# A decoder layer on one core: head norm without the normaliser's reciprocal, its root on ScalarE, states subtracted in two parts, and a new order on all engines

## The chip, the core and the metric

The kernel runs on one core of a Trainium2 chip. A core has a matrix engine (TensorE, in rows PE, its weight loads PEld), VectorE (DVE), ScalarE (ACT), GpSimd (POOL), and SyncE (SP), which here issues all transfers. Each engine runs its own instructions strictly in order; between engines there are semaphores. Products land in PSUM, everything else lives in SBUF. The metric is the device time of one execution in microseconds, lower is better.

## The reference

Three residual blocks on x of 64 sequences, 64 positions, 128 features: a gated recurrence over the positions, an mLSTM attention of 4 heads of 32 features against a context of the same size, and a feed-forward with one shared and two routed experts of 512 hidden units. A layer norm stands in front of each. Of the second block, the part that the change touches:

```python
C = qk * D
sum_C_abs = jnp.abs(jnp.sum(C, axis=-1, keepdims=True))
normaliser = jnp.maximum(sum_C_abs, jnp.exp(-max_log_D))
C_norm = C / (normaliser + EPS)                     # EPS 1e-8
h = jnp.einsum('bhst,bhtd->bhsd', C_norm, vh)
mean = jnp.mean(h, axis=-1, keepdims=True)
var = jnp.mean((h - mean) ** 2, axis=-1, keepdims=True)
h_norm = (h - mean) / jnp.sqrt(var + LN_EPS)        # LN_EPS 1e-5
h_norm = h_norm * scale                             # scale = 1 + out_w
```

and of the first block, whose steps follow one another:

```python
s = jnp.tanh(state @ A.T + u_t)
s = gate_t * s + (1.0 - gate_t) * inp_t
```

## The kernel before

Positions are prepared in 8 chunks of 8 (layer norm, input, gate: the operations called prep, base and c2). The 64 steps of the recurrence run over all sequences at once; a step is a product on TensorE (step_mm, L835), a tanh on ScalarE (step_th, L621) and one instruction on VectorE (step_w, L1102). The rest runs in 8 groups of 16 sequences and 32 positions: groups 0 to 3 take the first half of the positions and so need steps 0 to 31, groups 4 to 7 need all steps.

A group passes through these operations, each on one engine: states (POOL, L491: the state is the difference of two stored tensors, 128x512), out_product (PE, L974), x1 with its statistics (DVE), the root of the layer norm (POOL, L471), q (DVE, L1075), q_turn and q_out (PE, ACT L717), gates (PE, L1002), softplus (ACT: Abs L725, Exp L727, Ln L729), scans (DVE, L1213 to L1228), bounce (SP: rows are stored to HBM and read back, broadcast, into the tile arg, L434 and L442), a_cols, mask (POOL, L569), arg (DVE, L1233), the exponential (ACT, L741), qk (PE, L1026), c_diag (DVE, L1242), pv (PE, L1038), the head norm, x2 with its statistics, a root on POOL again, x3, the turn of x3 (PE; ACT L706 and DVE L1173 split it in two parts), then 12 pairs l1 (three products, L910 to L912) and l2 (one, L921) with a relu on ScalarE between them (L693), and the output (y_out, y_turn, o, store).

The value columns are centred beforehand, so the mean of h is zero. The head norm of the kernel before runs like this: pv leaves the products and, as a 33rd column, their sum in PSUM (ps_att). DVE takes the larger of the sum and the floor (L1254), the larger of that and the negated sum (L1256), adds EPS (L1258), takes the reciprocal (L1260) and multiplies the 128x512 products by it into h_n (L1262). ScalarE squares h_n (L746), DVE sums by heads (L1266), POOL scales, adds LN_EPS (L469) and raises to the power -0.5 (L471), DVE multiplies (h_y, L1271), POOL multiplies by 1 + out_w (L576), DVE adds to x1 (x2, L1277).

The order on every engine is written out in a table PLAN: for each operation the slots at which its group, chunk or step comes. Each engine's program loops over the slots in turn and, within a slot, over its operations, so a slot number sets nothing but the order on each engine. `fill` is a product into ps_mix whose result nobody reads (L937). ScalarE holds one set of function tables at a time; a load of another set (ACT_TABLE_LOAD) is put in where the next function is not in the present set, and `table` loads by hand the set that has both Exp and Ln.

## Time and profile before

| | before |
|---|---|
| runs, median (lowest to highest) | 329.56 us (327.1 to 330.44) of 3 |
| the profiled execution | 330.47 us, span 328.7 us |
| mean granted clock of TensorE | 0.986 |
| busy: PE, PEld | 301.8 us (92%), 218.0 us (66%) |
| busy: DVE, ACT, POOL | 217.4 us (66%), 162.3 us (49%), 141.7 us (43%) |
| 12 l1 and l2 of 8 groups, first to last | 107.4 to 322.9 us |

The span runs from the first instruction's start to the last one's end; rows give starts from the start of the span. PE's busy time is modelled, since products overlap.

### The profile page before, as it was taken

The numbers are of one execution on the slowest core, as the hardware profiler recorded it, in microseconds if no ns is written. First come the engines' busy times: TensorE is split into PE (matmuls) and PEld (weight loads), VectorE is DVE, ScalarE is ACT, GpSimd is POOL, SyncE is SP. The second block draws the span as 40 slices with busy tenths as digits, with TensorE's granted clock in tenths as the row PEclk, the third lists the DMA queues.
The fourth block names the chain that finished last, engine by engine and source line by source line (L and its number), as shares of the span: only waits on it lengthen the run. The fifth ranks groups of instructions, "written<-read, shape, count | busy, mean of one in ns | idle before, by whom it ended". The sixth has DMA issues, their size and how long they took to land. (4 is left out here: it accounts for less than half of the span.)

```text
span 328.7 us, 6442 instructions
## 1 busy us (share of the span) xinstructions
PE 301.8 (92%) x2249; PEld 218.0 (66%) x2249; DVE 217.4 (66%) x669; ACT 162.3 (49%) x332; POOL 141.7 (43%) x151
## 2 busy tenths in 40 slices
PE   1769997989789999999998998999999999999993
PEld 1668886877768866776675666666666765765661
DVE  2554445785868886886678677698878768735100
ACT  2524444274664285367555634654535555344541
POOL 4632146717253285164527624743670454351300
PEclk9969999999999999999999999999999999999998
DMA  4911820107202102101210200030120012100001
GB/s 114 233 44 45 213 53 17 32 4 167 61 6 60 35 2 65 35 1 42 57 49 17 68 7 27 1 99 0 35 65 2 2 41 56 34 0 1 20 14 32
DMA packets 23969, 15.24 MB, mean 46 GB/s; under 512 B 2537, under 2 KB 21506, under 8 KB 23938
## 3 DMA queue, kind: packets, MB, share of 16 engines
q1 hardware_dynamic: 23938, 14.84, 17.8%
q8 instruction: 18, 0.29, 0.4%
q14 instruction: 13, 0.11, 0.1%
HBM read 12.67 MB, written 2.16 MB: 45 GB/s over the span
## 5 line engine op out<-in xcount | busy, mean ns | idle before, releaser
L921 PE MATMUL ps_l<-hid,w_sb 128*128 128x512 f32 x192 | 94.1, 598 | 0.0
L693 ACT ACTIVATE hid<-ps_l,bias_cols 128x512 f32<-128x512 f32 x96 | 65.0, 685 | 48.1 <-PE ps_l L912 41.9
L910 PE MATMUL ps_l<-x_hi,w_hi 128*128 128x512 f32 x96 | 55.0, 573 | 1.0 <-ACT hid L693 1.0
L921 PEld LDWEIGHTS ps_l<-hid,w_sb 128*128 128x128 f32 x192 | 34.2, 189 | 18.9 <-issue 12.5
L912 PE MATMUL ps_l<-x_hi,w_lo 128*128 128x512 f32 x96 | 37.9, 394 | 0.0
L911 PE MATMUL ps_l<-x_lo,w_hi 128*128 128x512 f32 x96 | 37.6, 391 | 0.0
L621 ACT ACTIVATE ps_pre<-ps_pre 128x64 f32<-128x64 f32 x64 | 13.4, 210 | 41.7 <-PE ps_pre L835 40.7
L1102 DVE SCALAR_TENSOR_TENSOR neg_tg<-neg_tg,ps_pre 128x64 f32<-128x64 f32 x64 | 13.9, 218 | 29.6 <-ACT ps_pre L621 29.4
L835 PEld LDWEIGHTS ps_pre<-neg_tg,a_neg 128*128 128x128 f32 x126 | 22.2, 198 | 12.4 <-DVE neg_tg L1102 9.5
L910 PEld LDWEIGHTS ps_l<-x_hi,w_hi 128*128 128x128 f32 x96 | 18.1, 189 | 13.4 <-issue 8.4
L835 PE MATMUL ps_pre<-neg_tg,a_neg 128*128 128x64 f32 x126 | 23.6, 270 | 3.6 <-DVE neg_tg L1102 2.9
L555 POOL TENSOR_TENSOR x_hi<-x_hi 128x512 fp32r<-128x512 f32 x8 | 10.3, 1286 | 35.3 <-DVE x_lo L1176 35.3
L911 PEld LDWEIGHTS ps_l<-x_lo,w_hi 128*128 128x128 f32 x96 | 18.2, 190 | 10.0 <-issue 8.6
L491 POOL TENSOR_TENSOR s_t<-c,neg_tg 128x512 f32<-128x512 f32 x8 | 15.9, 1993 | 20.5 <-PE ps_mix L974 14.2
L471 POOL TENSOR_TENSOR h_rstd<-h_ve,minus_half 128x16 f32<-128x16 f32 x8 | 23.5, 2932 | 0.7
L569 POOL TENSOR_TENSOR decay<-causal,a_cols 128x1024 f32<-128x1024 f32 x8 | 15.5, 1937 | 12.9 <-ACT a_cols L736 12.9
L912 PEld LDWEIGHTS ps_l<-x_hi,w_lo 128*128 128x128 f32 x96 | 18.0, 188 | 4.2
L1242 DVE SCALAR_TENSOR_TENSOR c_diag<-ps_att,decay 64x1024 f32<-64x1024 f32 x16 | 19.5, 1216 | 1.0 <-PE ps_att L1026 0.5
L937 PE MATMUL ps_mix<-w_nat,ident 128*128 128x256 f32 x64 | 19.3, 396 | 0.1
L469 POOL TENSOR_SCALAR var_g<-mv_g 128x4 f32<-128x4 f32 x16 | 3.7, 230 | 35.8 <-DVE mv_g L1070 35.2
L1187 DVE COPY q_heads<-q_t 32x512 f32<-32x512 f32 x32 | 18.0, 561 | 0.4
L471 POOL TENSOR_TENSOR rstd_g<-var_g,minus_half 128x4 f32<-128x4 f32 x16 | 17.5, 1094 | 1.3
(178 smaller groups left out, 590.5 us busy)
## 6 DMA issues: line engine op xcount, KB each, us to landing
arg<-row_scratch SPq DMA_DIRECT2D x16, 256.0 KB, 4.0
x_tb<-in_x SPq DMA_DIRECT2D x16, 128.0 KB, 3.0
ctx_nat<-in_ctx SPq DMA_DIRECT2D x8, 256.0 KB, 4.4
x_g<-in_x SPq DMA_DIRECT2D x32, 64.0 KB, 3.0
out_x<-x SPq DMA_DIRECT2D x32, 64.0 KB, 1.8
w_nat<-in_L_ffn_w SPq DMA_DIRECT2D x1, 512.0 KB, 7.0
row_scratch<-nm_rows SPq DMA_DIRECT2D x32, 2.0 KB
w_sb<-in_L_ffn_w SPq DMA_DIRECT2D x1, 512.0 KB, 4.1
```

What stands on the lines that cost most here:

```text
L471: pool.tensor_tensor(dst, ve, minus_half[:, 0:width], ALU.pow).then_inc(signal, 1)
L491: pool.tensor_tensor(s_t[:], c2[:, t0 + 1:t0 + SH + 1, b0:b0 + GB].rearrange("p t b -> p b t"), w2n[:, t0:t0 + SH, b0:b0 + GB].rearrange(" ...
L569: pool.tensor_tensor(decay[:], causal[:, h0:h0 + SH].unsqueeze(1).to_broadcast([P, 2 * R, SH]), a_cols[:, g % NBG].unsqueeze(2).to_broadca ...
L693: act.activation(hid[:, m % 3, :], ps_l1[k % 2][:], ACT.Relu, bias=bias_cols[:, k:k + 1]).then_inc(hid_ready, 1)
L835: pe.matmul(ps_pre[t // CT % 2][:, col:col + NB], a_neg[:], w2n[:, t - 1, :], start=False, stop=True, skip_group_check=True).then_inc(pre_ ...
L910: pe.matmul(ps_l1[k % 2][:], w1_hi[:, e, col:col + P], x3_hi[:, e, :], start=True, stop=False)
L911: pe.matmul(ps_l1[k % 2][:], w1_hi[:, e, col:col + P], x3_lo[:, e, :], start=False, stop=False)
L912: pe.matmul(ps_l1[k % 2][:], w1_lo[:, e, col:col + P], x3_hi[:, e, :], start=False, stop=True).then_inc(l1_done, 1)
L921: pe.matmul(ps_l2[:], w2_sb[:, k, :], hid[:, n % 3, :], start=(k == 0), stop=(k == NK - 1)).then_inc(l2_done, 1)
L937: pe.matmul(ps_mix[:, 0:2 * P], ident[:], w_nat[:, 0:2, :].rearrange("p n d -> p (n d)"), start=True, stop=True)
L1187: last = dve.tensor_copy(q_heads[r, :, h, :], q_t[r])
L1242: last = dve.scalar_tensor_tensor(c_diag[r, :, j, :], ps_att[r].rearrange("p a (c s) -> p (a c) s", s=SH), DH ** -0.5, decay[r], ALU.mult, ...
```

## The change

The head norm is computed on the products u as they stand, without dividing by the normaliser n: the root is taken of the sum of the squares of u plus 32 LN_EPS n^2 instead, which gives the same quotient. DVE keeps the two maxima, limits n to 1e18 and forms 32 LN_EPS n^2; ScalarE squares u straight from PSUM; DVE sums and adds the term; h_u is u times 1 + out_w, read from PSUM by DVE; ScalarE takes Ln and then Exp of -0.5 times it (h_rstd); DVE multiplies and adds. POOL has no part in it any more. The tile ow1_rows is twice as wide. qk of the next group, which overwrites ps_att, now waits for h_u.

States are subtracted in two instructions, positions 0 to 23 and 24 to 31 of a group's half, each with a semaphore of its own; the first needs the steps up to 24 (or 56) only. The table PLAN is new from end to end, also that of operations which are otherwise as they were. Core of the diff:

```diff
 PLAN = {
-    "states": (220, 233, 307, 474, 648, 693, 750, 844),
-    "h_rstd": (369, 482, 596, 700, 792, 882, 969, 1045),
-    "table": (761,),
+    "states1": (233, 248, 350, 539, 662, 755, 794, 910),
+    "states0": (191, 241, 346, 447, 554, 673, 765, 856),
+    "h_rstd": (384, 495, 608, 715, 810, 890, 988, 1061),
+    "h_u": (374, 491, 597, 712, 797, 889, 986, 1059),
+    "table": (266, 375, 607, 669),
...
-            def states(i):
+            def states(i, h):
                 b0, t0 = first_batch(i), SH * half(i)
-                pool.wait_ge(w_ready, t0 + SH)
-                pool.wait_ge(c2_ready, (t0 + SH) // CT)
+                lo, hi = ((0, SH - CT), (SH - CT, SH))[h]
+                pool.wait_ge(w_ready, t0 + hi)
+                pool.wait_ge(c2_ready, (t0 + hi) // CT)
                 if i >= 1:
                     pool.wait_ge(op_done, i)
...
-                for g in at("h_rstd", n):
-                    rstd(h_var[:], h_ve[:], h_rstd[:], h_var_ready, g + 1, R, 1.0 / DH, h_rstd_ready)
-                for g in at("h_out", n):
-                    pool.wait_ge(h_y_ready, g + 1)
...
                 for g in at("h_square", n):
-                    act.wait_ge(h_n_ready, g + 1)
+                    act.wait_ge(norm_ready, g + 1)
                     if g >= 1:
                         act.wait_ge(x2_ready, g)
-                    act.activation(h_y[:], h_n[:], ACT.Square).then_inc(h_sq_ready, 1)
+                    hp = ps_att[:, :, 0:2 * NH * (DH + 1)].rearrange("p a (g c) -> p a g c", c=DH + 1)
+                    act.activation(h_y[:].rearrange("p (a g) d -> p a g d", a=2), hp[:, :, :, 0:DH], ACT.Square).then_inc(h_sq_ready, 1)
+                for g in at("h_rstd", n):
+                    act.wait_ge(h_var_ready, g + 1)
+                    if g >= 1:
+                        act.wait_ge(x2_ready, g)
+                    then(act.activation(h_ln[:], h_var[:], ACT.Ln, scale=1.0 / DH))
+                    settle()
+                    act.activation(h_rstd[:], h_ln[:], ACT.Exp, scale=-0.5).then_inc(h_rstd_ready, 1)
...
-                    pe.wait_ge(s_ready, g + 1)
+                    pe.wait_ge(s_ready[0], g + 1)
+                    pe.wait_ge(s_ready[1], g + 1)
...
-                        pe.wait_ge(h_n_ready, g)
+                        pe.wait_ge(h_u_ready, g)
...
                     then(dve.tensor_tensor(nv[0], total, floor_exp[:].rearrange(two, a=2), ALU.max))
                     settle()
-                    then(dve.scalar_tensor_tensor(nv[1], total, -1.0, nv[0], ALU.mult, ALU.max))
-                    settle()
-                    then(dve.tensor_scalar(norm[:, 2], norm[:, 1], N_EPS, None, ALU.add))
-                    settle()
-                    then(dve.reciprocal(norm[:, 3], norm[:, 2]))
-                    settle()
-                    dve.tensor_tensor(h_n[:].rearrange("p (a g) d -> p a g d", a=2), hp[:, :, :, 0:DH],
-                                      nv[3].unsqueeze(3).to_broadcast([P, 2, 2 * NH, DH]), ALU.mult).then_inc(h_n_ready, 1)
+                    dve.scalar_tensor_tensor(nv[1], total, -1.0, nv[0], ALU.mult, ALU.max).then_inc(norm_ready, 1)
+                    dve.wait_ge(norm_ready, g + 1)
+                    then(dve.tensor_scalar(norm[:, 2], norm[:, 1], N_EPS, N_MAX, ALU.add, ALU.min))
+                    settle()
+                    then(dve.scalar_tensor_tensor(norm[:, 3], norm[:, 2], DH * LN_EPS, norm[:, 2], ALU.mult, ALU.mult))
                 for g in at("h_var", n):
                     dve.wait_ge(h_sq_ready, g + 1)
-                    dve.reduce_sum(h_var[:], h_y[:], AX_X).then_inc(h_var_ready, 1)
+                    if g >= 1:
+                        dve.wait_ge(h_rstd_ready, g)
+                    then(dve.reduce_sum(h_var[:], h_y[:], AX_X))
+                    settle()
+                    dve.tensor_tensor(h_var[:], h_var[:], norm[:, 3], ALU.add).then_inc(h_var_ready, 1)
+                for g in at("h_u", n):
...
-                    dve.tensor_tensor(h_y[:], h_n[:], h_rstd[:].unsqueeze(2).to_broadcast([P, R, DH]), ALU.mult).then_inc(h_y_ready, 1)
+                    dve.wait_ge(h_u_ready, g + 1)
+                    then(dve.tensor_tensor(h_y[:], h_u[:], h_rstd[:].unsqueeze(2).to_broadcast([P, R, DH]), ALU.mult))
```

The order on TensorE at the start, from the last products that make step 0's input up to step 3; x_tb and ctx_nat are turned by a product with ident, and the 128x64 products are steps 1, 2 and 3. Before:

```order
L870 MATMUL ps_pre<-inp,b_t 128x128 x2
L874 MATMUL ps_pre<-c,a_pos 128x128 x4
L754 MATMUL ps_l_0<-ident,x_tb 128x128 x4
L835 MATMUL ps_pre<-neg_tg,a_neg 128x64
L754 MATMUL ps_l_0<-ident,ctx_nat 128x128 x4
L835 MATMUL ps_pre<-neg_tg,a_neg 128x64
L798 MATMUL ps_l_1<-xn_t,w_in_t 128x256 x2
L835 MATMUL ps_pre<-neg_tg,a_neg 128x64
```

Of the change:

```order
L876 MATMUL ps_pre<-inp,b_t 128x128 x2
L880 MATMUL ps_pre<-c,a_pos 128x128 x4
L943 MATMUL ps_mix<-w_nat,ident 128x256 x14
L841 MATMUL ps_pre<-neg_tg,a_neg 128x64
L760 MATMUL ps_l_0<-ident,x_tb 128x128 x4
L943 MATMUL ps_mix<-w_nat,ident 128x256
L841 MATMUL ps_pre<-neg_tg,a_neg 128x64
L760 MATMUL ps_l_0<-ident,ctx_nat 128x128 x4
L841 MATMUL ps_pre<-neg_tg,a_neg 128x64
```

Fourteen fills stand between the input of step 0 and step 1, and the turn of chunk 1 now stands behind step 1.

The order on ScalarE around the head norm of group 0; h_y<- is the square, abs_f and ln_f are the softplus of group 1, xn_t a chunk's copy, ps_pre<-ps_pre a step's tanh. Before, from the softplus on (the root is on POOL):

```order
L725 ACTIVATE abs_f<-ps_mix,bias_cols 128x128
L727 ACTIVATE abs_f<-abs_f 128x128
L729 ACT_TABLE_LOAD
L729 ACTIVATE ln_f<-abs_f 128x128
L594 ACTIVATE xn_t<-ps_l_0 128x512
L746 ACTIVATE h_y<-h_n 128x512
L603 ACT_TABLE_LOAD
L603 ACTIVATE neg_tg<-ps_l,half_neg_bgate 128x512
```

Of the change, from the square to the root (h_ln, h_rstd) and the load that brings the tanh back:

```order
L745 ACTIVATE h_y<-ps_att 128x512
L715 ACTIVATE q_t<-ps_mix 128x512
L619 ACTIVATE ps_pre<-ps_pre 128x64
L656 ACT_TABLE_LOAD
L723 ACTIVATE abs_f<-ps_mix,bias_cols 128x128
L725 ACTIVATE abs_f<-abs_f 128x128
L727 ACTIVATE ln_f<-abs_f 128x128
L592 ACTIVATE xn_t<-ps_l_0 128x512
L677 ACTIVATE b_part<-bias_cols 128x1
L679 ACTIVATE b_sum<-b_part,bias_cols 128x1
L750 ACTIVATE h_ln<-h_var 128x16
L752 ACTIVATE h_rstd<-h_ln 128x16
```

q_out and the softplus of group 1 have moved behind the square of group 0, and the root stands behind both.

The order on POOL from the states of groups 0 and 1 to the first mask, in the change (24 and 8 are the positions of each part, 16 the sequences; w_lo is a part of the feed-forward weights; before, the three w_lo stood ahead of the states):

```order
L494 TENSOR_TENSOR s_t<-c,neg_tg 128x16x24
L494 TENSOR_TENSOR s_t<-c,neg_tg 128x16x8
L494 TENSOR_TENSOR s_t<-c,neg_tg 128x16x24
L494 TENSOR_TENSOR s_t<-c,neg_tg 128x16x8
L471 TENSOR_SCALAR var_g<-mv_g 128x4
L473 TENSOR_TENSOR rstd_g<-var_g,minus_half 128x4
L471 TENSOR_SCALAR var_tb<-mv_tb 128x4
L473 TENSOR_TENSOR rstd_tb<-var_tb,minus_half 128x4
L551 TENSOR_TENSOR w_lo<-w_nat,w_hi 128x512 x3
L573 TENSOR_TENSOR decay<-causal,a_cols 128x1024
```

Each group's states are two rows, and the three w_lo now stand between them and the mask of group 0.

## Rows read from the trace of the kernel before

**Rows 1.** By stretch: start:end, length; busy (count) of PE, PEld, DVE, ACT, POOL; clock, DMA

```profile
14.90:18.50 3.60, 0.00 (x0) 0.00 (x0) 3.60 (x5) 0.73 (x2) 2.96 (x3) 1.00 0.39 85
18.50:25.50 7.00, 6.47 (x27) 5.94 (x28) 3.69 (x21) 2.23 (x6) 1.22 (x2) 0.52 0.17 48
57.00:107.30 50.30, 45.71 (x439) 39.11 (x438) 39.63 (x132) 26.91 (x61) 23.21 (x20) 1.00 0.22 54
107.30:323.00 215.70, 211.89 (x1569) 141.39 (x1568) 150.29 (x424) 110.67 (x196) 94.97 (x78) 1.00 0.11 29
```

**Rows 2.** Timeline of the start: start, duration (us), engine, line, operation, tiles, idle before

```profile
14.15 4.36 DVE L1075 TENSOR_SCALAR x_tb<-x_tb,mv_tb,rstd_tb 128x128 f32<-128x128 f32 x4
...
15.90 1.82 POOL L534 MEMSET c_diag<- 128x2048 f32 x1
...
19.27 0.52 PE L835 MATMUL ps_pre<-neg_tg,a_neg 128*128 128x64 f32 x2
```

**Rows 3.** Timeline: two fills, one fill, one step's product (two passes each)

```profile
62.45 1.03 PE L937 MATMUL ps_mix<-w_nat,ident 128*128 128x256 f32 x4
...
75.01 0.60 PE L937 MATMUL ps_mix<-w_nat,ident 128*128 128x256 f32 x2
...
75.44 0.33 PE L835 MATMUL ps_pre<-neg_tg,a_neg 128*128 128x64 f32 x2
```

**Rows 4.** Timeline: VectorE's part of step 8 and of step 31

```profile
32.46 0.22 DVE L1102 SCALAR_TENSOR_TENSOR neg_tg<-neg_tg,ps_pre 128x64 f32<-128x64 f32 x1 [0.77 <-ACT ps_pre L621]
...
56.73 0.22 DVE L1102 SCALAR_TENSOR_TENSOR neg_tg<-neg_tg,ps_pre 128x64 f32<-128x64 f32 x1 [0.25 <-ACT ps_pre L621]
```

**Rows 5.** Timeline of group 0 from the states to the first c_diag

```profile
57.02 1.99 POOL L491 TENSOR_TENSOR s_t<-c,neg_tg 128x512 f32<-128x512 f32 x1 [1.50 <-DVE neg_tg L1102]
...
68.67 1.28 ACT L729 ACT_TABLE_LOAD   x1
...
72.18 0.23 DVE L1223 TENSOR_SCALAR nm_rows<-m_rows 128x128 f32<-128x128 f32 x1
...
80.75 1.22 DVE L1233 TENSOR_TENSOR decay<-decay,arg 128x1024 f32<-128x1024 f32 x1
81.89 3.08 DVE L1075 TENSOR_SCALAR q_nat<-x,mv_g,rstd_g 128x128 f32<-128x128 f32 x4
...
85.03 1.21 DVE L1242 SCALAR_TENSOR_TENSOR c_diag<-ps_att,decay 64x1024 f32<-64x1024 f32 x1
```

**Rows 6.** Timeline of group 0's head norm

```profile
89.83 0.17 DVE L1254 TENSOR_TENSOR norm<-ps_att,floor_exp 128x16 f32<-128x16 f32 x1 [0.72 <-PE ps_att L1038]
...
91.60 0.62 ACT L746 ACTIVATE h_y<-h_n 128x512 f32<-128x512 f32 x1
...
93.32 2.99 POOL L471 TENSOR_TENSOR h_rstd<-h_ve,minus_half 128x16 f32<-128x16 f32 x1
...
97.11 1.27 POOL L576 TENSOR_TENSOR h_y<-h_y,ow_rows 128x512 f32<-128x512 f32 x1 [0.80 <-DVE h_y L1271]
...
98.42 0.69 DVE L1277 TENSOR_TENSOR x<-x,h_y 128x512 f32<-128x512 f32 x1 [1.07 <-POOL h_y L576]
```

**Rows 7.** Timeline: first and last of group 1's softplus on ScalarE

```profile
87.98 0.38 ACT L725 ACTIVATE abs_f<-ps_mix,bias_cols 128x128 f32<-128x128 f32 x1
...
90.02 0.31 ACT L729 ACTIVATE ln_f<-abs_f 128x128 f32<-128x128 f32 x1
```

**Rows 8.** Timeline from group 0's x2 to the first l1

```profile
99.04 1.91 POOL L569 TENSOR_TENSOR decay<-causal,a_cols 128x1024 f32<-128x1024 f32 x1 [0.66 <-ACT a_cols L736]
...
104.55 1.97 PE L1026 MATMUL ps_att<-q_heads,ctx_t 128*64 128x128 f32 x32
...
105.12 0.69 DVE L1173 TENSOR_TENSOR x_lo<-ps_mix,x_hi 128x512 fp32r<-128x512 f32 x1 [0.22 <-ACT x_hi L706]
...
107.36 0.48 PE L910 MATMUL ps_l<-x_hi,w_hi 128*128 128x512 f32 x1
```

**Rows 9.** The page's costliest groups, the relus: busy, mean ns, idle before, releaser

```profile
L693 ACT ACTIVATE hid<-ps_l,bias_cols 128x512 f32<-128x512 f32 x96 | 65.0, 685 | 48.1 <-PE ps_l L912 41.9
```

194 lines of the change are left out of this document (99 added, 95 removed), and 78 rows, old and new, of the table PLAN.

## The prediction, made before the changed kernel ran

> **What bounds the kernel now.** Read the table of busy time by stretch first. From 107.3 us, where the first feed-forward product starts, to 323.0 us TensorE is busy for 211.89 of 215.70 us at full clock; no other engine passes 150.29 [rows 1]. That stretch is TensorE's work and little else: at most 3.8 us can be won inside it. Ahead of it TensorE is not the bound. In 57.0 to 107.3 its busy time is 45.71 of 50.30, but the fill products (matmuls whose result nobody reads) are in that sum, and between 14.9 and 18.5 us it does nothing; from 18.5 to 25.5 the granted clock is 0.52, the lower of its two levels, 1.2 GHz [rows 1]. So the second thing to read is the timeline up to 107.36 us, the first l1 [rows 8]: it is one chain, 32 steps of the recurrence (PE, ACT, DVE in turn) up to 56.95 [rows 4], then group 0's attention, head norm and second norm [rows 5, 6, 8]. Whatever that chain loses, the TensorE-bound stretch starts earlier. The order of TensorE's instructions puts the same matmuls ahead of the first l1 in both kernels, but for one out_product of group 2 (four matmuls) that now stands behind it and two more fills ahead; so what is left to do after the first l1 is the same work, and its 221.3 us (107.4 to 328.7) carry over. The forecast is therefore the first l1's new time plus 221.3.
>
> **The start, up to step 31: 1.5 us less.** The gap at 14.9 is DVE's: four TENSOR_SCALARs took 4.36 us, beside POOL's memset of 1.82, and step 0's product waits behind them; step 1 reaches TensorE at 19.27 [rows 2]. All of that code is unchanged. The new order puts 14 fills into the gap. Two fills took 1.03 us in the record and one took 0.60, so one more costs 0.43 [rows 3]; 14 take 6.0, from 14.9 to 20.9, which is 1.6 later than 19.27. In exchange TensorE has not been idle, so I expect no fall to the lower clock. Before, steps 1 to 8 went from 19.27 to 32.68, 13.4 us; the 23 steps from there to 56.95 took 1.055 each [rows 4]. In the new order about two products of 0.43 stand between two early steps, which with the step's own 0.33 [rows 3] makes 1.2; I take eight at 1.21, 9.7, so that step 8 ends at 30.6 instead of 32.7, and 23 steps at 1.08 (the first part of the states now shares POOL and DVE with them), 24.8: step 31 ends at 55.4, 1.5 earlier. Bounds: 1.6 later, if the clock falls all the same; 2.7 earlier, if the early steps too run at 1.055 and the later ones as before.
>
> **Group 0's chain from step 31 to l1: 6.0 us less (50.4 to 44.4).**
> States: the subtraction of 128x512 took 1.99 [rows 5]; three quarters of it now run before step 31, and a quarter, 0.50, behind it: 1.5 less. A second instruction each time costs POOL perhaps 0.1, hidden, since POOL loses the root and the product of eight head norms (2.99 and 1.27 each [rows 6], 34 us of its time in all).
> Softplus: the table load of 1.28 in front of Ln [rows 5] is now issued ahead of q_out, while ACT waits for group 0's q: 1.3 less. The negated maxima, ready at 72.41 (72.18 plus 0.23), come 2.8 earlier in all.
> The bounce through HBM is as it was: 72.41 to 80.75 where DVE adds arg [rows 5]. New on POOL are three w_lo subtractions ahead of the mask, each of the size of the 1.27 product [rows 6]; they fill most of that time. I charge 0.3; nothing if the mask is still done first, up to 2 if it is late.
> From arg to the first c_diag: 4.28 (80.75 to 85.03), because four TENSOR_SCALARs of q_nat took 3.08 in between [rows 5]. They move behind c_diag, two of another kind stay: 0.9 less; but then q_nat stands between c_diag and the head norm, 0.2 more.
> The head norm: 9.28 from 89.83 to the end of x2 at 99.11 [rows 6]. Gone from the path are POOL's root (2.99) and product (1.27), and DVE's reciprocal and product by it. Yet ACT's row order has q_out(1), a tanh, a table load, softplus(1), a copy of 128x512 and the two small b2 sums between the square and the root of group 0. Priced: the two maxima 0.38 and the square 0.69 with their gaps; then 0.62 for q_out as for the square, 0.22 for the tanh as for a step's DVE part [rows 4], softplus with its load 2.35 (87.98 to 90.33 [rows 7]), the copy 0.62, four small ones (b2, Ln, Exp) at most 0.31 each, 1.24, as Ln's 0.31; h_y and x2 0.74 each with the gap: 7.6, that is 1.7 less. DVE's sum, its added 16 columns and h_u lie under ACT's 5 us. Were that queue not there, 4.1 would do: 3.5 us more to be won, the far bound.
> Second norm: before, POOL's mask of 1.91 began at 99.04 and held up the variance [rows 8]; it now stands behind: 0.6 less. From x_lo (105.81) to l1 (107.36), 1.55 with an out_product and qk(1) in front [rows 8]: 0.5 less without the former (bounds 0 and 1.55).
> Sum: 2.8 + 0.9 + 1.7 + 0.6 + 0.5 less, 0.3 + 0.2 more: 6.0.
>
> Table loads: the built order has 10 where there were 12; the preloads are among them, and the one in front of softplus(1) is on the path above at 1.28. That is the whole of it: 87.98 plus 0.38, about 0.31 and 1.28 gives 89.95, and Ln begins at 90.02 [rows 5, 7]. The Trainium skill, "ScalarE: Activation LUTs", section "What ACT_TABLE_LOAD costs", adds a drain of about 1.38 us to each switch, which speaks against a root on this engine: by it the sum would be 1.4 longer. The trace has no room for that drain.
>
> **After the first l1: nothing.** Each later head norm is also some 3 to 5 us shorter, but TensorE works through another group's products meanwhile. Edits costed at nothing: ps_att is now held until h_u, some 0.7 to 2 us longer, and qk of the next group waits for it, but qk(1) came at 104.55 [rows 8], 13 us behind the square at 91.60 [rows 6]; q_out and the relus stand ahead of the root on ACT, whose 110.67 of 215.70 leave half its time [rows 1]. Bounds: 3.8 less (all of TensorE's idle time), or 4.8 more (one relu of 0.685 [rows 9] in front of each of seven roots, all of it passed on to TensorE).
>
> **Sum.** 1.5 + 6.0 = 7.5 less. The profiled execution took 330.47 us (span 328.7 and 1.8 around it), which gives 323.0; it lies 0.9 above the median of the three runs, 329.56, and on that the sum is 322.1. I say 322.
>
> **Rivals.**
> A. The clock falls anyway, or the fills only delay: step 1 comes 1.6 later and nothing is won, 3.1 worse than the forecast: 325. For it: the fills are pure cost if another wait follows at once. Against: before, the fall came straight behind the idle gap, and the later stretches shown are at 1.00 [rows 1].
> B. More is won: the later, shorter head norms also remove TensorE's 3.8 us of waits, or ACT reaches the root of group 0 earlier: 318. For it: 4.3 us of POOL's work (2.99 and 1.27 [rows 6]) leave each head norm's path. Against: the waits there are many and small.
> C. The time is handed back: group 1's scans are tied to softplus(1), which moves only as far as the root does, so relative to l1 its c_diag and pv come some 4 us later; if the products put between do not cover that, TensorE waits 4 to 6: 327, within 1%.
> D. Slower. The root now stands in ACT's one queue behind relus, and a relu waits for its l1 on TensorE (ACT's idle time ahead of the relus was 48.1 us [rows 9]). If x3 of the next group is late for that reason, TensorE stops. It decides from 1.1 us a group on (7.5 over seven groups); at 1.6 it ends at 333. For it: x_lo of a group ended within 2 us of its l1 in group 0 [rows 8], and one wait per group is enough. Against: POOL's root took 2.99 and the root's two small activations under 0.7, so there are over 2 us to lose first.
> E. That the change does not shorten the chain at all (DVE or the bounce decides, and ACT's queue eats the rest): 328 to 330.
>
> **How the numbers follow.** Chances: forecast 0.54 (own range 319 to 325), A 0.15, B 0.14, C 0.06, D 0.07, E 0.04. A measurement of this kernel, whose runs lie between 327.1 and 330.44, can hardly tell 1% (3.3 us) from no change. Faster by over 1% is below 326.3: nearly all of the forecast, B, and four fifths of A, about 0.79; within 1% takes the rest of A, C and E, 0.13; slower 0.08. The range leaves out D, E and the ends of B: 317 to 327.5.
>
> **What would show it.** Full clock from 18 to 26 us and step 1 near 20.9; step 31 done near 55.4; the first l1 near 99.9; states behind step 31 of 0.5; in group 0, 4 to 5 us between square and root on ACT; PE busy over 98% from the first l1 to the last l2, 215 to 216 us apart. A clock of 0.5 near 20, a first l1 after 103, or that distance over 219 would each break a step.

## The result: 325.35 us, a gain of 4.4 where 7.6 was forecast

The changed kernel takes 325.35 us (median of 20 runs, 324.37 to 327.92); the kernel before, run beside it, 329.73 (20 runs, 327.1 to 332.19). The ratio is 0.9898, with a 95% interval of 0.9873 to 0.9924: faster by about 1%. In means (326.0 against 329.8) the gain is smaller than in medians, since the median of the changed kernel lies among the faster of its runs. The forecast was 322.0.

The runs of the changed kernel stand at two levels, and the mean granted clock of TensorE tells them apart. Eleven took 324.37 to 325.64 at a mean clock of 0.999 or 1.0, eight took 327.39 to 327.92 at 0.986 to 0.988, and one 326.66 at 0.993. The kernel before hardly ever ran at full clock: of the 93 runs of it made beside the experiments, 91 lay between 0.976 and 0.994 (328.39 us at 0.989, 333.98 at 0.976), one at 0.995 (329.27) and one at 0.999 (327.31). The profiled execution of the changed kernel is one of the eight: 327.51 us, a span of 325.7.

The busy table by stretch of the changed kernel (start:end, length; then busy and count of PE, PEld, DVE, ACT, POOL; granted clock; DMA):

```profile
14.90:18.50 3.60, 3.60 (x21) 3.21 (x20) 3.12 (x5) 0.21 (x1) 3.51 (x4) 1.00 1.05 238
18.50:25.50 7.00, 6.82 (x44) 6.20 (x43) 2.94 (x16) 2.53 (x7) 3.41 (x5) 1.00 0.19 50
...
54.80:61.80 7.00, 6.20 (x23) 5.28 (x23) 3.10 (x12) 1.48 (x4) 1.59 (x2) 0.51 0.48 146
61.80:104.30 42.50, 38.37 (x389) 32.28 (x387) 32.22 (x113) 25.55 (x59) 19.79 (x20) 1.00 0.19 46
104.30:320.10 215.80, 212.11 (x1574) 141.30 (x1574) 155.83 (x442) 111.18 (x211) 67.09 (x63) 1.00 0.12 30
```

Beside [rows 1]: TensorE is no longer idle from 14.9 to 18.5, and the clock stays at 1.00 up to 25.5 where it was 0.52. But a fall to the lower level now stands at 54.8 to 61.8, in the last steps of the first half of the recurrence and in group 0's states. The last stretch, first l1 to last l2, is 215.80 long with 212.11 of TensorE's work in it, where [rows 1] has 215.70 and 211.89.

The timeline up to the first l1 (start, duration, engine, line, operation, tiles, idle time before and what ended it), with the rows that answer to [rows 2, 4, 5, 6, 8]:

```profile
15.24 6.21 PE L943 MATMUL ps_mix<-w_nat,ident 128*128 128x256 f32 x28
...
19.83 0.49 DVE L1070 BATCH_NORM_STATS2 bn_tb<-x_tb 128x6 f32<-128x128 f32 x2 [1.82 <-DMA x_tb<-in_x]
...
21.29 0.33 PE L841 MATMUL ps_pre<-neg_tg,a_neg 128*128 128x64 f32 x2
...
56.88 0.22 DVE L1109 SCALAR_TENSOR_TENSOR neg_tg<-neg_tg,ps_pre 128x64 f32<-128x64 f32 x1 [1.65 <-ACT ps_pre L619]
...
57.18 0.63 POOL L494 TENSOR_TENSOR s_t<-c,neg_tg 128x128 f32<-128x128 f32 x1 [7.60 <-DVE neg_tg L1109]
...
64.69 1.28 ACT L656 ACT_TABLE_LOAD   x1
...
70.94 0.23 DVE L1230 TENSOR_SCALAR nm_rows<-m_rows 128x128 f32<-128x128 f32 x1
...
72.89 2.53 POOL L551 TENSOR_TENSOR w_lo<-w_nat,w_hi 128x512 fp32r<-128x512 f32 x2 [7.20 <-ACT w_hi L682]
...
76.28 1.26 POOL L551 TENSOR_TENSOR w_lo<-w_nat,w_hi 128x512 fp32r<-128x512 f32 x1 [0.87 <-ACT w_hi L682]
...
77.50 1.91 POOL L573 TENSOR_TENSOR decay<-causal,a_cols 128x1024 f32<-128x1024 f32 x1
...
80.28 0.22 DVE L1109 SCALAR_TENSOR_TENSOR neg_tg<-neg_tg,ps_pre 128x64 f32<-128x64 f32 x1 [1.52 <-ACT ps_pre L619]
80.42 1.22 DVE L1240 TENSOR_TENSOR decay<-decay,arg 128x1024 f32<-128x1024 f32 x1
...
81.56 1.77 DVE L1102 SCALAR_TENSOR_TENSOR c<-neg_tg,inp 128x512 f32<-128x512 f32 x1
...
83.91 1.21 DVE L1249 SCALAR_TENSOR_TENSOR c_diag<-ps_att,decay 64x1024 f32<-64x1024 f32 x1
...
88.52 0.17 DVE L1261 TENSOR_TENSOR norm<-ps_att,floor_exp 128x16 f32<-128x16 f32 x1 [0.26 <-PE ps_att L1045]
...
90.49 1.28 ACT L656 ACT_TABLE_LOAD   x1
...
93.96 0.22 ACT L752 ACTIVATE h_rstd<-h_ln 128x16 f32<-128x16 f32 x1
...
94.88 0.29 DVE L1235 TENSOR_TENSOR nmc_rows<-nm_rows,cs_rows 128x128 f32<-128x128 f32 x1
95.08 0.68 DVE L1287 TENSOR_TENSOR h_y<-h_u,h_rstd 128x512 f32<-128x512 f32 x1
95.80 0.69 DVE L1293 TENSOR_TENSOR x<-x,h_y 128x512 f32<-128x512 f32 x1
...
97.91 0.69 POOL L471 TENSOR_SCALAR var_g<-mv_g 128x4 f32<-128x4 f32 x1 [11.37 <-DVE mv_g L1077]
...
102.94 0.69 DVE L1180 TENSOR_TENSOR x_lo<-ps_mix,x_hi 128x512 fp32r<-128x512 f32 x1 [1.80 <-ACT x_hi L704]
...
104.38 0.48 PE L916 MATMUL ps_l<-x_hi,w_hi 128*128 128x512 f32 x1
```

Step 31 ends at 57.10 (56.95 before), and the first l1 starts at 104.38 (107.36 before). So 3.0 us of the span were won ahead of the first l1, all of it between step 31 and l1 (50.4 to 47.3), and nothing behind it. The larger part of the gain came where the forecast put it, behind step 31; the 1.5 us ahead of step 31 did not come. The forecast had the first l1 at 99.9.

### The profile page after: what moved, and what is told of

It is laid out like the page before. It is cut to its first block, busy times and chain, and to the rows that moved or that the text cites. A ratio compares the mean times of both kernels' runs of the same rounds, so it can differ in the third digit from the quotient of the medians.

```text
span 325.7 us, 6478 instructions
## 1 busy us (share of the span) xinstructions
PE 303.5 (93%) x2253; PEld 218.8 (67%) x2253; DVE 217.6 (67%) x677; ACT 162.1 (50%) x346; POOL 109.7 (34%) x135
## 3 DMA queue, kind: packets, MB, share of 16 engines
q1 hardware_dynamic: 23938, 14.84, 18.2%
## 4 chain that ended last, share of the span: by engine, by line
PE 82%; DVE 9%; ACT 3%; issue 2%; DMA 1%; POOL 0%; SPq 0%; DVEq 0%; POOLq 0%
PE ps_l L927 24%; PE ps_l L916 7%; PE ps_l L918 6%; PE ps_l L917 6%; PE ps_att L1033 5%; PE ps_mix L760 5%; PE ps_pre L841 4%; PE ps_att L1045 4%; PE ps_mix L943 3%; PE ps_mix L981 3%; DVE q_nat L1082 2%; PE ps_mix L1009 2%; PE ps_l L804 2%; PE ps_l L791 2%; DVE c_diag L1249 2%
## 5 line engine op out<-in xcount | busy, mean ns | idle before, releaser
L916 PE MATMUL ps_l<-x_hi,w_hi 128*128 128x512 f32 x96 | 52.8, 550 | 0.0
L619 ACT ACTIVATE ps_pre<-ps_pre 128x64 f32<-128x64 f32 x64 | 13.4, 210 | 40.6 <-PE ps_pre L841 39.5
L841 PEld LDWEIGHTS ps_pre<-neg_tg,a_neg 128*128 128x128 f32 x126 | 21.2, 191 | 10.4 <-DVE neg_tg L1109 7.3
L494 POOL TENSOR_TENSOR s_t<-c,neg_tg 128x384 f32<-128x384 f32 (+1 forms) x16 | 17.9, 1125 | 30.1 <-PE ps_mix L981 19.1
L841 PE MATMUL ps_pre<-neg_tg,a_neg 128*128 128x64 f32 x126 | 22.9, 264 | 2.9 <-DVE neg_tg L1109 2.5
L471 POOL TENSOR_SCALAR var_g<-mv_g 128x4 f32<-128x4 f32 x16 | 5.0, 315 | 59.5 <-DVE mv_g L1077 59.2
L917 PEld LDWEIGHTS ps_l<-x_lo,w_hi 128*128 128x128 f32 x96 | 18.2, 190 | 9.0 <-issue 7.4
L1169 DVE TENSOR_TENSOR x<-ps_mix,x 128x512 f32<-128x512 f32 x8 | 5.5, 691 | 21.7 <-PE ps_mix L760 21.6
L1045 PEld LDWEIGHTS ps_att<-v_ones,c_diag 128*64 128x64 f32 x512 | 15.6, 138 | 5.4 <-DVE c_diag L1249 4.6
L943 PE MATMUL ps_mix<-w_nat,ident 128*128 128x256 f32 x68 | 17.8, 391 | 1.3 <-DVE g_i L1204 1.3
L1045 PE MATMUL ps_att<-v_ones,c_diag 128*64 128x33 f32 x512 | 16.5, 224 | 1.3 <-DVE c_diag L1249 1.3
```

Of the source, the lines that this page charges most:

```text
L494: pool.tensor_tensor(s_t[:, :, lo:hi], c2[:, t0 + lo + 1:t0 + hi + 1, b0:b0 + GB].rearrange("p t b -> p b t"), w2n[:, t0 + lo:t0 + hi, b0: ...
L841: pe.matmul(ps_pre[t // CT % 2][:, col:col + NB], a_neg[:], w2n[:, t - 1, :], start=False, stop=True, skip_group_check=True).then_inc(pre_ ...
L916: pe.matmul(ps_l1[k % 2][:], w1_hi[:, e, col:col + P], x3_hi[:, e, :], start=True, stop=False)
L917: pe.matmul(ps_l1[k % 2][:], w1_hi[:, e, col:col + P], x3_lo[:, e, :], start=False, stop=False)
L943: pe.matmul(ps_mix[:, 0:2 * P], ident[:], w_nat[:, 0:2, :].rearrange("p n d -> p (n d)"), start=True, stop=True)
L1045: last = pe.matmul(ps_att[S * b:S * b + S, m // 2, col:col + DH + 1], c_diag[:, R * b + NH * m + h].rearrange("p j s -> p (j s)"), v_ones[ ...
```

## The experiments

The kernels of the experiments are named e1 to e18, as in the table. Slots in the diffs are those of the changed kernel's table; a fraction stands between two slots, and `+` adds. Line numbers in the rows are each kernel's own. The last four columns are of the profiled execution, in us: where step 31 ends on DVE, where the first l1 starts, their distance, and first l1 to last l2.

| kernel | median (lowest to highest) | ratio to before, 95% interval | mean clocks of the runs | step 31 | first l1 | distance | l1 to l2 |
|---|---|---|---|---|---|---|---|
| before | 329.73 (327.1 to 332.19) | | see above | 56.9 | 107.4 | 50.4 | 215.5 |
| changed | 325.35 (324.37 to 327.92) | 0.9873 to 0.9924 | 11 at 0.999 or 1.0, 9 at 0.986 to 0.993 | 57.1 | 104.4 | 47.3 | 215.6 |
| e1 | 327.60 (327.01 to 328.62) | 0.9918 to 0.9965 | 0.993 to 0.998 | 57.6 | 103.5 | 45.9 | 217.0 |
| e2 | 330.45 (329.23 to 332.78) | 0.9991 to 1.005 | 9 at 0.996 or more, 3 at 0.988 to 0.991 | 56.8 | 107.1 | 50.4 | 215.5 |
| e3 | 326.64 (324.57 to 327.6) | 0.9859 to 0.9924 | 0.982 to 0.994 | 57.0 | 103.1 | 46.0 | 215.6 |
| e4 | 334.86 (331.89 to 337.27) | 1.0088 to 1.0216 | 0.969 to 0.986 | 56.3 | 108.7 | 52.4 | 215.6 |
| e5 | 333.06 (332.49 to 335.48) | 1.0068 to 1.0166 | 0.977 to 0.987 | 56.3 | 110.5 | 54.2 | 215.5 |
| e6 | 326.71 (325.78 to 330.26) | 0.9893 to 0.9964 | 9 at 0.997 or more, 3 at 0.983 to 0.987 | 56.0 | 102.9 | 46.9 | 215.4 |
| e7 | 325.46 (324.62 to 327.51) | 0.9833 to 0.9931 | 5 at 0.996 or more, 1 at 0.993 | 57.1 | 103.1 | 45.9 | 215.6 |
| e8 | 345.74 (344.88 to 347.77) | 1.0446 to 1.0563 | 0.969 to 0.981 | 56.6 | 104.8 | 48.2 | 233.5 |
| e9 | 327.35 (326.38 to 329.53) | 0.9887 to 0.9942 | 10 at 0.995 or more, 2 at 0.990 | 55.6 | 101.5 | 45.9 | 217.5 |
| e10 | 327.52 (327.0 to 327.94) | 0.9895 to 0.9964 | 0.996 to 0.999 | 56.3 | 104.0 | 47.8 | 215.5 |
| e11 | 324.98 (324.46 to 325.36) | 0.9801 to 0.9872 | 0.996 to 1.0 | 56.6 | 102.1 | 45.6 | 215.5 |
| e12 | 324.31 (323.55 to 325.38) | 0.9785 to 0.9861 | 4 at 0.996 or 0.997, 2 at 0.993 | 54.5 | 100.4 | 45.9 | 215.6 |
| e13 | 325.08 (324.22 to 325.56) | 0.9809 to 0.9872 | 0.992 to 0.997 | 55.1 | 102.2 | 47.1 | 215.4 |
| e14 | 324.86 (324.38 to 326.01) | 0.9816 to 0.9877 | 0.993 to 0.999 | 54.8 | 101.6 | 46.8 | 215.5 |
| e15 | 327.58 (325.24 to 329.37) | 0.9879 to 0.9945 | 0.977 to 0.994 | 55.1 | 104.8 | 49.7 | 215.4 |
| e16 | 323.79 (322.94 to 325.5) | 0.9811 to 0.9901 | 5 at 0.995 or more, 1 at 0.993 | 55.3 | 100.8 | 45.6 | 215.4 |
| e17 | 324.54 (323.51 to 325.96) | 0.9831 to 0.9933 | 0.992 to 0.999 | 55.0 | 100.9 | 45.9 | 215.4 |
| e18 | 325.44 (324.74 to 327.29) | 0.9883 to 0.9958 | 0.993 to 1.0 | 55.3 | 102.5 | 47.3 | 217.1 |

Kernels with the same order up to step 31 end that step at 55.6 to 57.1 (e7, e9, e11, e10); the loads of x come at other moments in each execution. So distances are compared, not times of day, where the question is what lies behind step 31.

### The start and the clock: e1, e2, e3

e1 puts fills back where the new order took them out (of the 15 fills that stood between the products of steps 8 and 32 before, six are left):

```diff
 # fill
+181.5, 187.5, 192.5, 197.5, 202.5, 208.5, 208.6, 211.5, 211.6, 215.5, 220.5, 226.5
```

> The changed kernel with 12 more fill products, one or two beside most of the steps 21 to 31 (they read what the other fills read, and nobody reads their result). Clock theory: the changed kernel loses about 2.7 us in those runs in which the granted clock falls to 0.5 near 55 us, and it falls because the steps 8 to 31 kept only 6 of the 15 fills they had before. Then no stretch of 0.5 shows before the tail, every run has a mean clock of 0.999 or more, and all runs lie at 324.2 to 325.5, with none at 327. Queue theory: the shortfall is all in waits of group 0's chain (the mask behind w_lo, the root behind softplus on ACT) and the clock falls or not for another reason: runs at both 324.7 and 327.5 as without the fills. Third case: 12 fills of 0.43 us delay the steps they stand beside, 5 us of TensorE's time, of which some reaches the chain: 326 to 329 in all runs at full clock.

e2 is the kernel before with the early fills alone, e3 the changed kernel without them:

```diff
 # e2, on the kernel before: fill
+fourteen slots between step_mm 0 (slot 0) and step_mm 1 (slot 14)
 # e3, on the changed kernel: fill
-11, 13, 14, 16, 17, 19, 20, 21, 22, 23, 24, 25, 26, 27
```

> The kernel before, with nothing changed but 14 more fills between step 0 and step 1. The prediction's start term: no fall to the lower clock near 19 us, step 1 some 2 us later, step 8 done at 30.3 to 30.6 instead of 32.7, and since the steps 9 to 31 keep their 15 fills and their pace of 1.055, step 31 ends near 54.6 instead of 56.95, 2.3 earlier: profiled span near 326.4, median 327.4. If the fills only delay: 331.3. If the late fall of the changed kernel comes from the 14 early fills and not from the missing later ones, this kernel too shows a 0.5 near 55 us and a loss of some 2.7: 330.

> The changed kernel without its 14 fills ahead of step 1. Clock theory: TensorE is idle from 14.9 to about 18.5 as before, the clock falls to 0.5 at about 19, step 1 comes 2.0 us earlier and step 8 ends at 32.7 instead of 30.3: 2.4 us longer than the changed kernel at full clock, 327.1; and if the clock falls again near 55 us, 329.8. If the start fills bring nothing: 324.7 to 325.4, with step 8 near 30.5.

The busy tables by stretch of e2 (first two lines) and of e3:

```profile
14.90:21.30 6.40, 6.40 (x34) 5.63 (x32) 4.90 (x13) 0.74 (x2) 4.11 (x5) 1.00 0.28 56
21.30:25.50 4.20, 3.59 (x29) 3.38 (x28) 1.61 (x8) 2.23 (x6) 0.07 (x1) 1.00 0.26 74
...
56.80:107.10 50.30, 45.76 (x440) 39.16 (x439) 39.59 (x132) 26.91 (x61) 23.28 (x20) 1.00 0.23 54
```

```profile
14.90:18.50 3.60, 0.55 (x5) 0.55 (x6) 2.99 (x5) 0.29 (x2) 3.51 (x4) 1.00 1.05 255
18.50:26.00 7.50, 6.44 (x28) 5.58 (x27) 3.56 (x18) 2.45 (x7) 3.27 (x5) 0.55 0.16 42
```

The fills do what was expected of them to the clock: 1.00 in e2, 0.55 without them in e3. They do not pay. In e2 step 1 goes out at 21.74 instead of 19.27, 2.5 later; steps 1 to 8 then take 10.8 instead of 13.4, 2.6 less. So step 8 ends at 32.5, where it ended at 32.68 at half clock [rows 2, 4], and the kernel is as fast as before (ratio 1.002). In e3 step 8 ends at 30.8 in spite of the fall, in the changed kernel with fourteen fills at 30.3. So the two microseconds that step 8 gained came from the new order of the chunks' work, and not from the fills. (About one of them lies ahead of step 1: step 0's part on DVE ends at 17.9 in e3 and 18.0 in the changed kernel, at 19.0 before and in e2; over all traces of the new order it ends between 15.1 and 19.7.) The expectation for e3 of 2.4 us longer fell, since its best runs, 324.57 to 325.02 at 0.990 to 0.994, stand beside the changed kernel's 324.7. Fourteen fills cost as much as the fall that they prevent.

In e1 no run shows the level of 0.986 to 0.988, but all lie at 327 to 328.6: the third case. Steps 24, 26, 27 and 31, which had other matmuls beside them, took 1.5 or 1.6 us each where 1.1 is the pace without the new fills; steps 28 and 29, with nothing but two fills, took 1.09 instead of 0.99. Steps 9 to 31 took 28.2 in all, against 26.2 in e3, whose clock held there too. Its profiled execution has another fall, from 113.7 to 117.1, behind the first l1.

### Fills beside steps 27 and 28, and fewer at the start: e7, e12, e17

```diff
 # e7: fill
+208.4, 208.6 (beside step 27), 211.4, 211.6 (beside step 28)
 # e12: e7, and of the 14 early fills only the first 8
-22, 23, 24, 25, 26, 27
 # e17: e7, and only the first 5
-19, 20, 21, 22, 23, 24, 25, 26, 27
```

> The changed kernel with 4 more fills, two each beside steps 27 and 28, which have nothing else on TensorE (in the run with 12 more fills these two steps kept their pace of 1.1 us with two fills each, while steps that had other matmuls too went from 1.1 to 1.5). If TensorE's near idleness in steps 26 to 29 is what lets the clock fall near 55 us: no run with a mean clock of 0.986 to 0.988, step 31 at 56.0 to 56.3, and all runs at 324.4 to 325.2. If four fills are too few: again two levels, 324.7 and 327.5, in shares like 11 to 8.

> The changed kernel with the four fills beside steps 27 and 28 and 8 instead of 14 fills ahead of step 1. If the fills ahead of step 1 delay it one for one: step 1 comes 2.4 us earlier than behind 14 fills, limited by the idle time that then opens; and if 8 fills (3.5 us) still keep the clock up, 323 to 324 at full clock, better than the changed kernel. If the clock falls near 19 as it does without fills: 324.6 to 326.2, as without any. If step 1 is not what steps 5 to 31 wait for (the loads of x and the work of DVE ahead of steps 8 and 9 decide): 324.6 at full clock, no gain either way.

> As the run with 8 start fills and the four fills beside steps 27 and 28, with 5 start fills. If each fill ahead of step 1 still delays it by 0.43: step 1 comes 1.3 us earlier, near 19, and the kernel takes 322.5 to 323.3 at full clock. If DVE's part of step 0, near 18.2, is what step 1 waits for, with 8 fills ending at 18.7 to 19.5: at most 0.7 better, 323.2 to 324. If 5 fills leave TensorE idle long enough for the clock to fall near 19: a mean clock of 0.982 to 0.990 and 324.6 to 326.2, as without any.

TensorE's rows of the changed kernel just before its clock fell at 54.8, the products of steps 27 to 30 and what stood between:

```profile
51.43 0.33 PE L841 MATMUL ps_pre<-neg_tg,a_neg 128*128 128x64 f32 x2
52.32 0.43 PE L841 MATMUL ps_pre<-neg_tg,a_neg 128*128 128x64 f32 x2 [0.55 <-DVE neg_tg L1109]
53.30 0.43 PE L841 MATMUL ps_pre<-neg_tg,a_neg 128*128 128x64 f32 x2 [0.55 <-DVE neg_tg L1109]
53.58 0.65 PE L824 MATMUL ps_pre<-inp,b_t 128*128 128x256 f32 x2
54.29 0.43 PE L841 MATMUL ps_pre<-neg_tg,a_neg 128*128 128x64 f32 x2
```

That is what the engine did: single products of a step, 0.55 us idle before two of them. With two fills each in those two gaps (e7) none of six runs showed the level of 0.986 to 0.988, against eight of twenty; and five of the six took 324.62 to 326.24 at 0.996 and more. In e9, e10 and e11 below, which share these four fills, it is the same: of 31 runs of the four kernels none is at that level, and three are at 0.990 or 0.993; nor is any of the 42 runs of e12 to e14 and e16 to e18. So these fills hold the clock there. They cost 0.1 us in each of steps 28 and 29 (1.09 instead of 0.99).

The start of e12 on TensorE, and its row of the busy table for the stretch in which TensorE used to be idle:

```profile
15.08 3.62 PE L943 MATMUL ps_mix<-w_nat,ident 128*128 128x256 f32 x16
18.53 0.33 PE L841 MATMUL ps_pre<-neg_tg,a_neg 128*128 128x64 f32 x2
```

```profile
14.90:18.50 3.60, 3.60 (x20) 3.21 (x19) 3.34 (x5) 0.21 (x1) 3.51 (x4) 1.00 1.05 254
```

The eight fills end at 18.7, hardly behind step 0's part on DVE (18.2); step 1 goes out at 18.53 instead of 21.29, the clock stays at 1.00, and step 31 ends at 54.5. At 324.31 us (ratio 0.9823, 0.9785 to 0.9861) e12 is better than both kernels; its interval lies below the changed kernel's. With five (e17) nothing more is won: step 1 goes out at 19.02, right behind step 0's part on DVE (18.95), step 31 ends at 55.0, and three of six runs lie at 0.992 or 0.993. So some six of the fourteen fills were pure delay. At step 31 it is 2.6 us between e7 and e12, which happens to be six times 0.43; but the kernels with fourteen fills and the four new ones end that step anywhere from 55.6 to 57.1, those with eight from 54.5 to 55.3, and with eight step 1 can wait for step 0 instead (e14, e15, e16: 0.08 behind it). The times give about 1.2: e7's five runs at 0.996 and more average 325.3, e12's four 324.1.

### Norm and order apart: e4, e8

e4 has the new norm in the order of before, e8 the old norm in the new order.

```diff
 # e4: the table of before; h_rstd's slots now on ACT, h_out gone
+"h_u": right behind h_var (365.3, ...), "table": ahead of softplus(1) to (4)
+"states0" just ahead of "states1" = the old slots of "states"
 # e8: the head norm's code of before in the changed kernel's table
+"h_rstd" on POOL at its slots, "h_out": h_y + 0.5
```

> The new head norm alone (no division, root as Ln and Exp on ACT, weight folded into h_u) in the order of the kernel before: root at the place where POOL's stood, h_u right behind the sum of squares, states unsplit, no fills moved; the log/exp table is loaded ahead of softplus in groups 1 to 4. Group 0's square and root have nothing between them on ACT here. Queue theory: of the head norm's 9.28 us some 3.5 go, not the 1.3 that went in the changed kernel, because there q_out, a table load, softplus and b2 of group 1 stood between square and root: the first l1 near 104.0 to 104.5 and 326.5 us. If the rest of the head norm (DVE's scans of group 1 ahead of h_y, the variance behind POOL's mask) holds x2 anyway: at most 1.3 less, 328.5. If the later groups' roots on ACT, behind relus in the old order, stop TensorE: 331 or more.

> The changed kernel's order, with its split states and fills, but the head norm as it was before: division on DVE, root and product by the weight on POOL (at the places of the new root and right behind h_y). If the new norm itself carries the gain of the head norm: POOL's root ends near 95 and its product near 98, x2 ends at 98.5 instead of 96.5, and the kernel is 2 us slower than the changed one, 326.7 at full clock and 329.5 at the lower one. If the order alone carries what was won: 324.7 and 327.5 as the changed kernel. If the old norm also disturbs the later groups (POOL's 34 us of work): 329 or more at full clock.

Neither the norm nor the order gained anything without the other. In e4, on DVE and POOL:

```profile
93.60 0.68 DVE L1279 TENSOR_TENSOR h_u<-ps_att,ow_rows 128x512 f32<-128x512 f32 x1
...
97.50 0.68 DVE L1287 TENSOR_TENSOR h_y<-h_u,h_rstd 128x512 f32<-128x512 f32 x1
...
100.38 1.91 POOL L573 TENSOR_TENSOR decay<-causal,a_cols 128x1024 f32<-128x1024 f32 x1 [17.01 <-ACT a_cols L734]
...
102.66 1.08 POOL L473 TENSOR_TENSOR rstd_g<-var_g,minus_half 128x4 f32<-128x4 f32 x1
```

The root ends at 94.2, 2.1 us earlier than POOL's at 96.31 [rows 6]. But h_y stands behind the whole of group 1's scans on DVE and starts at 97.50; x2 starts 8.2 behind the first maximum (8.6 before), and then POOL's mask of group 1 stands ahead of the second variance, whose root ends at 103.74. The first l1 comes 52.4 behind step 31, and 331.89 us is the best run. (A fall of the clock from 84.9 to 88.3 in the profiled run has its part in that: from c_diag to the norm's first maximum it took 6.4 us, where 4.8 were needed before. Without it the distance would be about the old one, no shorter. All six runs have a low mean clock, 0.969 to 0.986.)

e8's busy table, up to the first l1 and from there:

```profile
56.60:104.80 48.20, 41.37 (x403) 34.41 (x403) 34.98 (x122) 25.54 (x58) 25.96 (x24) 1.00 0.24 62
104.80:338.20 233.40, 217.94 (x1574) 143.48 (x1573) 158.40 (x435) 108.75 (x196) 98.12 (x84) 0.98 0.11 27
```

In group 0 the old norm costs what was expected, 2.2 us (48.2 against 45.9 in e7). In the seven other groups it costs 17.9: the stretch from l1 to the last l2 is 233.40 long, 217.94 of it busy. TensorE's idle time there is 15.5 us instead of 3.7; those 11.8 are waits, since the new order leaves so little time between a group's pv and its l1. The other 6 are slower products: the clock fell from 194.2 to 197.7 and from 310.2 to 317.2, and all six runs lie at 0.969 to 0.981. So "after the first l1: nothing" does not mean that the norm is free there; the new order has spent the time that it saves.

### Group 0's states: e9, e14

```diff
 # e9: e7, and "states0": the slots of "states1" - 0.3
 # e14: e12, and for group 0 alone
-lo, hi = ((0, SH - CT), (SH - CT, SH))[h]
+if i == 0 and h == 0: return
+lo, hi = (0, SH) if i == 0 else ((0, SH - CT), (SH - CT, SH))[h]
```

> The changed kernel with the four fills beside steps 27 and 28, and the states taken in one piece again in time: both parts of each group's subtraction stand next to each other, where the second part stood. Chain theory (what is late after step 31 is late at the first l1): group 0's states end 1.5 us later, x1, q, the negated maxima and the first l1 come 1.0 to 1.5 later, at 104.3, and the kernel takes 325.9 to 326.3 at full clock. Queue theory (the first l1 is held by steps 40 to 45 and by group 1's chain in front of it on TensorE, group 0's chain has slack): the first l1 moves by less than 0.5, 324.7 to 325.2.

> The run with 8 start fills and the four fills beside steps 27 and 28, with group 0's states taken in one subtraction of 128x512 behind step 31, as before; the other groups keep two parts. Prediction's term: 1.5 us from step 31 to x1 and to the negated maxima (x1 starts 3.4 behind step 31 instead of 1.9 to 2.0). Chain theory: the first l1 comes 1.5 later, 325.1 to 326.0. TensorE theory: part of it is lost in the fills and waits between, the first l1 comes 0.5 to 1.0 later.

e9 missed its aim: nothing else stands on POOL ahead of group 0's second part, so the first part ran as soon as step 23 was done all the same, and the distance is 45.9. What it shows instead is 217.5 behind the first l1: in the later groups the early place of the first part is worth 1.9 us. e14 hits it:

```profile
54.88 1.92 POOL L496 TENSOR_TENSOR s_t<-c,neg_tg 128x512 f32<-128x512 f32 x1 [10.36 <-DVE neg_tg L1112]
...
55.26 2.09 DVE L1105 SCALAR_TENSOR_TENSOR c<-neg_tg,inp 128x512 f32<-128x512 f32 x1
58.05 0.69 DVE L1161 TENSOR_TENSOR x<-ps_mix,x_g 128x512 f32<-128x512 f32 x1 [0.70 <-PE ps_mix L984]
```

x1 starts 3.25 behind step 31's end, against 1.98 in e12, and the first l1 comes 46.8 behind it, against 45.9. The split is worth 1.3 at x1 and 0.9 at l1 (forecast: 1.5 at both).

### Group 0's decay: e6, e11, e16

```diff
 # all three: w_lo(0) and w_lo(2) behind the mask (315) on POOL
-"w_lo" 305, 309
+"w_lo" 316.5, 316.7
 # e11 on e7, e16 on e12: arg(0) 331 to 329.7, decay_exp(0) 338 to 334.5
 # e6, on the changed kernel: arg(0) 324.5, decay_exp(0) 328.5,
 #   c_diag(0) 331.2 and 331.4, pv(0) 347.5
```

> The changed kernel with group 0's decay pulled forward: two of three w_lo subtractions stand behind the mask on POOL, arg ahead of step 37 on DVE, its exponential ahead of step 37's tanh on ACT, both c_diag ahead of prep_c2(5) and pv ahead of base_a(5). Queue theory: the mask ends at 77.3 instead of 79.4, arg starts at 78 instead of 80.4, c_diag ends 2 to 3 us earlier, and so do the head norm and the first l1: 322 to 322.5 at full clock, 324.7 to 325.3 at the lower one. Rival: the loads of arg land only near 79 to 80 (they were issued at 73.4 and took 4 us and more), then arg is at most 1 us earlier: 323.7 at full clock. Work theory: TensorE only trades where it waits: 324.5 at full clock.

> The changed kernel with the four fills beside steps 27 and 28, two of three w_lo behind the mask on POOL, and arg ahead of step 37 on DVE with its exponential ahead of step 38's tanh; c_diag and pv stay where they are. Chain theory: the mask is done 3.7 us earlier (74.4 in the run where it was moved before), arg 1.5 to 2 us earlier, c_diag by as much unless prep_c2(5) and step 38 hold it, the first l1 up to 1.5 earlier: 323.2 to 324. Queue theory: c_diag stands behind prep_c2(5), step 38 and x_tb's norm on DVE, so it comes at most 0.5 earlier: 324.3 to 325.

> The run with 8 start fills and the four fills beside steps 27 and 28, and group 0's mask ahead of two of the three w_lo, arg ahead of step 37 and its exponential ahead of step 38's tanh. If the two edits add: the first l1 45.5 us behind step 31 as in the run with the mask alone (45.9 without), step 31 near 54.5 to 55.2, 323.1 to 324.1 at a mean clock of 0.996 and more. If TensorE's own order decides: no difference to 323.6 to 324.5.

The mask did come 2.5 us earlier in all three (it starts 16.5 behind step 31 instead of 19.0), and little of it arrives. In e16, the two w_lo behind the mask, arg and c_diag:

```profile
73.64 2.51 POOL L551 TENSOR_TENSOR w_lo<-w_nat,w_hi 128x512 fp32r<-128x512 f32 x2
...
75.47 1.76 DVE L1240 TENSOR_TENSOR decay<-decay,arg 128x1024 f32<-128x1024 f32 x1
...
80.36 2.45 DVE L1249 SCALAR_TENSOR_TENSOR c_diag<-ps_att,decay 64x1024 f32<-64x1024 f32 x2
```

arg starts 20.2 behind step 31 instead of 22.0 (in e11 0.26 us behind the landing of its last load, at 76.55, which is the next bound) but takes 1.76 instead of 1.22, beside the w_lo that now stand there, and c_diag starts 25.1 behind instead of 25.4: prep_c2(5), step 38 and a chunk's norm stand in between. The distance is 45.56 in e11 and e16 against 45.91 in e7 and 45.90 in e12: 0.35 won. In e6, c_diag came 2.1 earlier and pv too, but DVE's step 39 stands ahead of the norm, and its product stood behind base_a(5) on TensorE: the norm started 31.2 behind step 31, against 30.1 in e7.

### Group 0's root: e5, e10, e18

```diff
 # e10 (on e7) and e18 (on e12): table(1) 371.3, h_rstd(0) 371.7, h_u(0) 372.5,
 #   h_y(0) 379.3, x2(0) and its statistics 379.4 to 379.7, x3(0) 409.2, 409.4
 # e10 also: step 45 behind x3_turn(0), step 46's product behind that
 # e18 also: step_w(42) 379.8, ahead of the scans of group 1
 # e5, on the changed kernel: table(1) 355.5, h_rstd(0) 369.5, h_u, h_y, x2 behind h_var;
 #   steps 40 and 41 behind softplus(1)
```

> The changed kernel with group 0's head norm pulled together: on ACT the table is loaded before the square, and the root stands right behind the square, ahead of q_out(1), two tanhs and softplus(1); on DVE h_u, h_y, x2 and its statistics stand right behind the sum of squares, ahead of the scans of group 1; steps 40 and 41 move behind softplus(1). Queue theory (the 7.97 us of the head norm are ACT's and DVE's order): x2 ends at 92.5 to 93 instead of 96.5, and since the same matmuls stand ahead of it the first l1 comes some 3 us earlier: 321.7 where the clock stays up, 324.5 where it falls near 55 us. Rival, work theory (what counts is the real work that TensorE gets through before the first l1, not when x2 is ready): TensorE stands idle at step 41 instead, x3's transposes wait for group 1's a_cols as before, the first l1 comes at most 1 us earlier, 324 to 325.5 at full clock; or group 1, now later, hands it back: 326 or more.

> The changed kernel with the four fills beside steps 27 and 28 and a milder form of the earlier root: no step of the recurrence is held back for it. On ACT the root stands behind tanh 41 and the table load, ahead of softplus(1); on DVE h_y, x2 and its statistics stand ahead of the scans of group 1, x3 ahead of step 44; on TensorE x3's transposes stand ahead of step 45. Chain theory: x2 ends at 93 to 93.5 instead of 95.2 (at full clock), x3's transposes come 2 us earlier and the first l1 at 101 to 101.5: 322.7 to 323.2 at full clock. Queue theory: group 1's scans come 2 us later, a_cols(1) stands ahead of x3's transposes on TensorE and takes the gain back: 324.3 to 325.5. If the pace of steps 45 on or group 1's attention is hit: 326 or more.

> The run with 8 start fills and the four fills beside steps 27 and 28, with group 0's root ahead of softplus(1) on ACT, and h_y, x2, its statistics and step 42 ahead of the scans of group 1 on DVE, x3 ahead of step 44; TensorE's order is untouched. Chain theory: x2 ends 35.9 us behind step 31 instead of 38.0, x3 is ready 1.5 to 2 us earlier, the first l1 44 to 44.5 behind step 31 instead of 45.9, 322.2 to 323. TensorE theory: x2 and x3 are early, and x3's transposes wait for their turn behind step 45 and a_cols(1): first l1 at 45.6 to 46.2, 323.6 to 324.5. If the later scans of group 1 hold a_cols(1) up: 46.5 or more, 324.5 to 326.

All three bring x2 forward, by 3.9 us in e5 (it starts 33.5 behind step 31; 37.3 in e7) and by 2.0 in e10 and e18, and none brings the first l1 forward. e5 says little: holding steps 40 and 41 back put steps 42 to 45, which TensorE runs ahead of x3's transposes, to the back as well, and its clock fell from 91.7 to 101.9. But it does show the norm by itself: from the first maximum to the end of x2 it took 4.10 us (86.33 to 90.43). In e10 the steps 45 to 47 then stand between x3's transposes (100.20) and l1 (104.03), the last of them after 0.55 us of waiting. e18 leaves TensorE's order alone and shows what holds x3. DVE in it, and DVE in e7, over the 12.5 us from the norm's first maximum to the end of x3:

```profile
85.30:97.80 12.50, 9.62 (x82) 7.63 (x82) 11.36 (x41) 9.05 (x21) 1.46 (x2) 1.00 0.01 2
```

```profile
87.20:99.70 12.50, 10.85 (x96) 8.88 (x97) 11.47 (x42) 9.49 (x24) 1.87 (x2) 1.00 0.15 44
```

DVE (the third pair) is busy for 11.36 and 11.47 of 12.5 us. The same work of group 1, of the chunks and of the steps lies between the norm and x3 in both, only in another sequence, and x3 ends 42.4 behind step 31 where it ended 42.6 behind. What x3 needs is ready 2.5 us earlier, and x3 does not start: in e18 the second norm's root on POOL ends at 94.22, x3 starts on DVE at 96.62, and DVE has no gap in between (group 1's scans, step 43, a product of c2 and two copies).

```profile
93.09 1.13 POOL L473 TENSOR_TENSOR rstd_g<-var_g,minus_half 128x4 f32<-128x4 f32 x1
...
96.62 1.11 DVE L1082 TENSOR_SCALAR x<-x,mv_g,rstd_g 128x128 f32<-128x128 f32 x4
```

Then the rows of TensorE in e18:

```profile
97.92 0.43 PE L841 MATMUL ps_pre<-neg_tg,a_neg 128*128 128x64 f32 x2 [1.03 <-DVE neg_tg L1109]
...
99.71 0.60 PE L760 MATMUL ps_mix<-ident,x 128*128 128x128 f32 x4
```

Step 45's product waited 1.03 us for step 44, whose part on DVE now stands behind x3, and x3's transposes wait for their turn behind it: they start 44.4 behind step 31, 43.1 in e7. An order that puts x3 ahead of the c2 product and the copies was not run. (e18's 217.1 behind the first l1 holds a fall of the clock from 112.8 to 116.2.)

### Fills behind step 31: e13, e15

```diff
 # e13, on e12: fill
-381, 383
 # e15, on e12: fill
-316, 318, 321, 328, 334, 336, 339, 341, 352, 381, 383
```

> The run with 8 start fills and the four fills beside steps 27 and 28, without the two fills that stand ahead of prep_gate1(6) on TensorE. They write the bank of the gates' product, so the first of them waits until DVE has read it: at full clock TensorE stood still 1.3 us for it and then spent 1.1 on the two, at 90.2 to 92.7, and from there to the first l1 it had hardly a gap. TensorE theory (its own queue sets the first l1): the products behind start up to 2.4 us earlier, and the first l1 comes 44 to 45 us behind step 31 instead of 45.9: 322.4 to 323.5 at the mean clock of 0.996 (323.6 to 324.5 with the two fills). Chain theory (x2 and x3 of group 0 set it): nothing changes, 323.6 to 324.5. Clock: if the clock falls for want of them near 92 us, 1.3 us or more is lost.

> The run with 8 start fills and the four fills beside steps 27 and 28, without any of the eleven fills between a_cols_out(0) and h_y(0) (4.7 us of TensorE's time between 76 and 93 us). TensorE theory: the fills stand in front of real products, which come earlier; first l1 43 to 45 us behind step 31, 321 to 323 at full clock. Chain theory: they lie in time in which TensorE would wait anyway, 323.6 to 324.5. Clock: without them TensorE is idle for some microseconds near 78 to 84, the clock falls to 0.5 there, and 1.3 to 2.7 us is lost: 325 to 327.

Neither brought the first l1 nearer. In e13 five of six runs lie at 0.992 to 0.994, its one run at 0.997 took 324.22 (e12: 323.55 to 324.49), and its profile has a clock of 0.51 from 94.0 to 97.5. In e15 the clock was 0.50 from 83.0 to 89.8 and 0.51 from 96.6 to 100.1, and the distance 49.7. So the fills behind step 31 hold the clock. That they cost nothing is shown by the one run of e13 alone; in e15 arg started 1.0 us earlier without them (20.99 behind step 31), c_diag 0.25 earlier, and then the falls hid the rest.

## Why the prediction was right or wrong, point by point

**What failed, in the prediction's own terms.** Steps 9 to 31 at "1.08 each" took 1.14 (26.2 us, not 24.8) where the clock held. The way from the negated maxima to arg became 0.8 longer, not 0.3. The second norm became 0.4 longer, not 0.6 shorter. And for a fall of the clock near 55 us, which eight of twenty runs have, the sum had no term. The mechanism (one chain ahead of a stretch that carries over) was right; these sizes were not.

**Start, forecast 1.5 less, measured 0.15 more in the profiled run.** Step 1 at 20.9 (measured 21.3), full clock to 26 and step 8 at 30.6 (measured 30.3) came as said, but for another reason, as e2 and e3 show: the fills cost as much as the fall that they prevented. Two terms were wrong. Fourteen fills were costed as worth their time; beyond the eighth they only delay (e12: step 31 at 54.5). And steps 8 to 31 at "1.08 each, 24.8" took 26.8: 26.2 in kernels whose clock held there (e7, e3, e12), since steps 9, 14 and 15 took 1.5 to 2.0 us with other work ahead of them in the queues, and 0.6 more in the profiled run, where the clock fell.

**The clock.** The prediction looked for a fall near 20 and not for the one that the same change brought: it had counted fills ahead of step 1 and not the nine taken out between steps 8 and 32. Where the clock holds the changed kernel takes 324.7, where it falls 327.5, in eight runs of twenty. Of these 2.8 us the traces show 2.0 beside e7: 0.6 up to step 31 and 1.4 behind it. Where the other 0.8 lies is open, since no execution of the changed kernel with the clock held was traced.

**Group 0's chain, forecast 6.0 less, measured 3.1 less with the fall and 4.5 at full clock (e7).** Of e7: the negated maxima came 2.7 earlier relative to step 31 (forecast 2.8; in the profiled run 1.4, most of the rest is the half clock: out_product took 1.91 us in it and 1.10 in e7). From there to arg it is 0.8 longer (forecast 0.3). The third w_lo waited for its w_hi on ACT until 76.28 in the profiled run, so the mask stood until 79.4, 3 us later than before. Yet arg waited last for something else: it starts at 80.42, 1.0 behind the mask, right behind step 37's part on DVE (80.28). In e15, where step 37 comes earlier, arg starts at the mask's end. Nor was it the bounce alone that set arg before: there it stood behind a product of c2 at 80.15, 4.3 us behind the mask. From arg to c_diag 0.8 less (0.9). From c_diag to the norm 0.2 less (0.2 more). Head norm 7.97 instead of 9.28, 1.3 less (1.7): between square and root on ACT it is 4.1, as forecast, but h_y starts 0.9 behind the root (95.08 against 94.18), since group 1's scans stand ahead of it on DVE. From x2 to x_lo 0.4 more, where 0.6 less was forecast: the mask did leave, but step 42 and prep_c2(6) stand there now, POOL's variance took 0.69 where it takes 0.20 alone, and x3's transposes, ready at 101.0, wait until 101.5 for a chunk's products ahead of them. From x_lo to l1 0.8 less (0.5).

**The head norm's far bound, "without that queue 4.1 would do".** The 4.1 was right (4.10 in e5), but it was not the only queue. ACT's order did hold the root, as said (94.18 instead of the 91 that the square would allow); e18 takes that away and nothing arrives, because DVE, with 11.47 of 12.50 us busy from the norm to x3 (e7), gives the time to other work. The prediction read ACT's row order and took DVE's work to lie under it. Whether another order on DVE and TensorE could collect the 2 us is not shown.

**After the first l1: nothing.** Right: 215.5 before and 215.6 now, and 215.4 to 215.6 in every kernel that kept the new norm, the new order behind the first l1 and the clock. e8 and e9 show what holds it there: the short norm (17.9 us in e8, 6 of it two falls of the clock) and the early first part of the states (1.9). The count of what stands ahead of the first l1 was nearly right: four more fills, not two (68 passes of fills against 60), and step 48's product, too, now stands behind.

**The rivals.** A, with 325, gave the time, and half of its mechanism: the fills delay as much as they save. The clock fell, too, but elsewhere, and part of the miss lies in the chain, so that the number fits is partly luck. B did not come: TensorE's idle time behind the first l1 is 3.7 us, 3.8 before [rows 1]. C and D, group 1 handing the time back and the root behind relus, did not happen: the distance from the first l1 to the last l2 did not move.

**The sum of the miss, 3.35 us.** At full clock the first l1 would lie near 101.6 (the profiled 104.4 less the 2.8 between the two levels), 1.7 behind the forecast 99.9. The chain has 1.5 of them (45.9 for 44.4), so the start would have 0.2; that is an estimate from run times, and single traces scatter more (step 31 at 55.6 to 57.1 in e7 and e9 to e11). The mixture of clock levels adds 0.65 (325.35 less 324.7). The last 1.0 is the step that took 323.0 for the profiled execution down to 322: that the execution profiled before lay 0.9 above a median of three had nothing to do with the work that carries over.

**What stays open.** Between step 31 and the first l1 TensorE is idle for as long as before: in e2, which has the old order at full clock, 45.76 of 50.30 are busy, in e7 41.19 of 46.00 (idle 4.5 and 4.8). The distance shrank with TensorE's 4.6 us of work in it:

```profile
57.10:103.10 46.00, 41.19 (x403) 34.42 (x403) 35.05 (x123) 25.82 (x60) 21.40 (x21) 1.00 0.23 64
```

(440 matmul records there in e2, 403 in e7: ten passes of fills, eight of an out_product and one step's two, which now stand behind the first l1, the rest chunk work moved ahead of step 31.) Whether that work or group 0's chain is what set it cannot be told from these runs: making the chain longer moved l1 by nearly as much (e14), making it shorter moved l1 by 0.35 at most (e11, e16; e18 not at all).

## What to carry to other kernels

Before a chain is credited with a microsecond, look at how busy every engine on it is over the stretch that is to shrink: where one has over nine tenths of it filled with other groups' work, an operation that ends sooner only changes places in that queue. When an order moves work that keeps TensorE's clock up, list where it was taken from as well as where it went. A new operation and the order made for it are one change: each alone made this kernel slower, by 1.5% and by 5%, and the clock fell in every run of both.

## What the runs showed of the hardware

**VectorE and GpSimd hold each other up.** c2's product (128x512, two operands in SBUF) takes 0.69 us alone and took 1.77 from 81.56 in the changed kernel, 2.09 from 55.26 in e14: both times it ended 0.55 behind the end of a GpSimd subtraction or sum that had begun before it (80.77 + 2.01, 54.88 + 1.92). The other way round, GpSimd's variance took 0.69 at 97.91 instead of 0.20, and ended with the c2 product that began 0.05 earlier. The Trainium skill, "SBUF — State Buffer", section "Who interferes with whom", says that a VectorE instruction with two inputs in SBUF and a GpSimd instruction that reads SBUF exclude each other, and that the later one waits for the whole of the earlier; the traces agree. It took back 0.5 us of the second norm and 0.5 of e16's earlier mask.

**The table load.** 1.28 us from 90.49 in the changed kernel, and the next operation at 91.78; 1.28 from 94.20, and the tanh at 95.49. As in [rows 5, 7], nothing is added to the load. The Trainium skill, "ScalarE: Activation LUTs", section "What ACT_TABLE_LOAD costs", adds a drain of about 1.38 us to a switch; the trace again has no room for it.

**The clock's price.** Runs of the changed kernel with 7 us at half clock near 55 us are 2.8 us longer (324.7 at a mean clock of 0.999, 327.5 at 0.987), of which the traces show 2.0. Steps 1 to 8 of the order of before took 13.4 us with 7 us at half clock near 19 and 10.8 without (e2), and the fourteen fills that kept the clock up there put step 1 off by 2.5.
